# A graph network layer on one core: where TensorE and ScalarE do the block products between two batches of edges

**Profile.** How to read it: one execution, slowest core, us unless ns; L and a number is a source line. 1 busy time by engine, 2 the same in 40 slices (tenths; PEclk the granted TensorE clock), 3 DMA queues, 4 the chain that set the end, 5 groups by cost and what they waited for, 6 DMA issues and landing times.

```text
span 1560.6 us, 37667 instructions
## 1 busy us (share of the span) xinstructions
PE 1397.0 (90%) x10236; PEld 1043.9 (67%) x10236; DVE 1160.2 (74%) x4881; ACT 1107.3 (71%) x2709; POOL 1133.0 (73%) x1167
## 2 busy tenths in 40 slices
PE   3634999999999999999999999999999999999996
PEld 3533667777667677676777776767767777777774
DVE  5878677776777777777777777777777777777765
ACT  4936677777777777777777777777777777777764
POOL 7778777777777777777777777777777677777772
PEclk9965899999999999999999999999999999999997
DMA  8831122222222222222222222222222222222221
GB/s 215 228 84 43 52 57 66 63 64 57 62 61 57 63 60 56 64 58 62 61 60 59 60 60 59 61 61 59 59 61 60 59 61 62 60 59 63 63 60 37
DMA packets 96981, 105.95 MB, mean 68 GB/s; under 512 B 24262, under 2 KB 78266, under 8 KB 96778
## 3 DMA queue, kind: packets, MB, share of 16 engines
q0 software_dynamic: 37024, 75.90, 18.7%
q1 hardware_dynamic: 59754, 27.67, 6.4%
HBM read 90.66 MB, written 12.82 MB: 66 GB/s over the span
## 4 chain that ended last, share of the span: by engine, by line
PE 73%; DVE 12%; ACT 7%; issue 5%; DVEq 1%; POOL 1%; ACTq 1%; DMA 1%; SPq 0%; POOLq 0%
PE ps L713 33%; PE ps L702 15%; PE ps L691 10%; ACT blocks L874 5%; PE ps L660 2%; PE ps L683 2%; PE ps L646 2%; PE ps L661 1%; PE ps L665 1%; PE ps L610 1%; DVE ones_hot L1230 1%; PE ps L675 1%; DVE nodes L1274 1%; DVE nodes L1273 1%; DVE blocks L1178 1%
## 5 line engine op out<-in xcount | busy, mean ns | idle before, releaser
L539 POOL DMA_INDIRECT gh<-messages,idx x1093 | 1068.6, 978 | 379.0 <-issue 312.1
L874 ACT CAST blocks<-ps 128x396 f32 (+1 forms) x1512 | 774.8, 513 | 314.3 <-PE ps L702 205.9
L713 PE MATMUL ps<-mem,blocks 128*128 128x385 bf16 x3528 | 748.1, 328 | 0.0
L702 PE MATMUL ps<-ones_hot 128*128 128x396 bf16 (+1 forms) x1512 | 448.4, 334 | 68.9 <-ACT blocks L874 46.7
L713 PEld LDWEIGHTS ps<-mem,blocks 128*128 128x128 bf16 x3528 | 345.0, 98 | 185.1 <-issue 2.4
L1230 DVE TENSOR_SCALAR ones_hot<-iota_r,key 128x396 bf16<-128x396 f16 (+1 forms) x1512 | 462.6, 335 | 5.7 <-PE ps L702 5.1
L691 PEld LDWEIGHTS ps<-gh 128*128 128x128 f32 x2314 | 404.6, 195 | 57.8 <-DMA gh<-messages,idx 4.6
L691 PE MATMUL ps<-gh 128*128 128x64 f32 x2314 | 409.3, 261 | 3.7 <-DMA gh<-messages,idx 3.7
L702 PEld LDWEIGHTS ps<-ones_hot 128*128 128x128 bf16 x1512 | 169.0, 116 | 121.2 <-issue 61.0
L1229 DVE TENSOR_SCALAR ones_hot<-iota_l,idx 128x128 bf16<-128x128 bf16 x504 | 136.7, 271 | 2.6 <-PE ps L702 2.1
L1237 DVE TENSOR_TENSOR gh<-iota_n,key 128x320 f32<-128x320 f32 (+1 forms) x223 | 110.3, 495 | 2.4 <-issue 2.1
(11 more groups left out here) (201 smaller groups left out, 1525.4 us busy)
## 6 DMA issues: line engine op xcount, KB each, us to landing
gh<-messages,idx POOLq DMA_INDIRECT x1093, 3.3
nodes<-in_x_dram SPq DMA_DIRECT2D x95, 64.0 KB
out_dram<-nodes SPq DMA_DIRECT2D x95, 64.0 KB
mem<-in_x_dram SPq DMA_DIRECT2D x13, 448.0 KB
messages<-mem SPq DMA_DIRECT2D x12, 448.0 KB, 3.6
messages<-blocks SPq DMA_DIRECT2D x2, 448.0 KB, 3.1
mem<-in_x_dram,idx POOLq DMA_INDIRECT x54
gh<-in_src_dram SPq DMA_DIRECT2D x1, 768.0 KB
```

The costliest lines, as they stand in the source:

```text
L539: return nc.gpsimd.indirect_dma_start(out=gat[:, s % 4, k * D:(k + 1) * D], out_offset=None, in_=table, in_offset=bass.IndirectOffsetOnAxi ...
L702: nc.tensor.matmul(psA[b % 2][:, 0:n], low[:, j, :], R[:, b % NSEL, 0:n], start=True, stop=True).then_inc(built, 1)
L713: last = nc.tensor.matmul(psD, A[:, hi, 0:DCOL], parts[:, hi, 0:3 * D + 1], start=hi == 0, stop=hi == NT - 1)
L874: nc.scalar.copy(A[:, hi0:hi1, ds(at, DWIN)], psA[b % 2][:, 0:n].rearrange("p (i c) -> p i c", c=DWIN)).then_inc(taken, 1)
```

**Starting point.**

| what | value |
|---|---|
| time, median of 3 (lowest to highest) | 1560.92 us (1560.89 to 1562.37) |
| profiled execution: its time, its span | 1562.49 us, 1560.6 us |
| busy over the span: PE, DVE, ACT, POOL | 1397.0, 1160.2, 1107.3, 1133.0 us |
| busy in 400 to 800 us: PE, DVE, ACT, POOL | 379.64, 302.95, 296.61, 292.26 us |
| granted TensorE clock in 400 to 800 us | 1.00 |
| `build` matmuls, L702 | 1512, 334 ns each |
| `take_block` copies, L874 | 1512, 513 ns each |
| idle of PE ahead of L702 over the span | 68.9 us, of it 46.7 after ACT L874 |

**Task.**

```python
h = jnp.maximum(_layernorm(x), 0.0)
msg = jax.nn.relu(h[src] @ W1a.T) @ W1b.T
sums = jax.ops.segment_sum(msg, dst, num_segments=12500)
cnt = jax.ops.segment_sum(jnp.ones((212500, 1)), dst, num_segments=12500)
agg = layer_norm(sums / jnp.maximum(cnt, 1.0), ln1_g, ln1_b)
fx = layer_norm(h + (h - agg) * w, ln2_g, ln2_b)
out = jnp.concatenate([fx, agg], axis=1)
return x + jax.nn.relu(out @ W2a.T) @ W2b.T
```

**Modification.** The 42 block products of a batch were spread over 30 ticks, among them ticks 0, 1 and 2 of the batch in which they are applied. They are now spread over 27: the third part in ticks 3 to 11 of that batch, the first and second in ticks 13 to 21 and 22 to 30 of the batch before. TensorE's `build` calls move from behind the tile, node and raw steps of a tick to its head, and ScalarE's `take_block` calls too. Most node and raw steps move by one or two ticks, so that a tile of nodes holds its buffers for 20 ticks instead of 18; `add_dense` and `shift` move by one tick.

```diff
-                start[t] = max(start[t], start[t - 2] + 18)
+                start[t] = max(start[t], start[t - 2] + 20)
...
     build_at = {}
+    SPAN = (TICKS - 3) // 3
     for b in range(NBUILD):
         r, h, j = build_of(b)
-        p = begins(r - 1) + 14 + TICKS // 3 * h + TICKS // 3 * j // DN
+        p = (begins(r) + 3 if h == 2 else begins(r - 1) + 4 + SPAN * (h + 1)) + SPAN * j // DN
         build_at[p] = build_at.get(p, []) + [b]
...
                 for p in range(TICKS_ALL):
+                    for b in build_at.get(p, ()):
+                        build(b)
                     if p < END:
                         s, k = chunk_at[p]
...
-                        if o == 7:
+                        if o == 8:
                             turn_agg(t, q)
-                        if o == 12:
+                        if o == 13:
                             turn_fx(t, q)
-                        if o == 14:
+                        if o == 15:
                             hidden(t, q)
-                        if o == 16:
+                        if o == 17:
                             project(t, q)
                     g, o = raw_at(p)
-                    if o == 6:
+                    if o == 7:
                         turn_raw(g)
-                    if o == 8:
+                    if o == 10:
                         multiply_raw(g)
-                    for b in build_at.get(p, ()):
-                        build(b)
                     r, his = applies_at(p)
...
                 for p in range(TICKS_ALL):
+                    for block in build_at.get(p, ()):
+                        batch, h, j = build_of(block)
+                        if h == 0:
+                            columns[j] = column_of(batch, j)
+                        take_block(block, columns[j])
                     for t, o in nodes_at(p):
                         if o == 3:
...
-                        if o == 6:
+                        if o == 7:
                             scale_sum(*at)
-                        if o == 8:
+                        if o == 9:
                             scale_agg(*at)
-                        if o == 9:
+                        if o == 10:
                             std_mix(*at)
-                        if o == 11:
+                        if o == 12:
                             scale_mix(*at)
-                        if o == 13:
+                        if o == 14:
                             scale_fx(*at)
-                        if o == 15:
+                        if o == 16:
                             relu_hidden(*at)
                     g, o = raw_at(p)
                     if o == 3:
                         raw_std(g)
-                    if o == 5:
+                    if o == 6:
                         raw_h(g)
-                    if o == 7:
+                    if o == 8:
                         raw_keep(g)
-                    if o == 9:
+                    if o == 11:
                         raw_relu(g)
...
-                    for block in build_at.get(p, ()):
-                        batch, h, j = build_of(block)
-                        if h == 0:
-                            columns[j] = column_of(batch, j)
-                        take_block(block, columns[j])
...
-                            if p == combine_tick(r) + 4:
+                            if p == combine_tick(r) + 5:
                                 add_dense(r)
                                 shift(r)
...
-                            if o == 5:
+                            if o == 6:
                                 agg_norm(*at)
-                            if o == 6:
+                            if o == 7:
                                 weigh_h(*at)
-                            if o == 8:
+                            if o == 9:
                                 mix_stats(*at)
-                            if o == 10:
+                            if o == 11:
                                 mix_norm(*at)
-                            if o == 17:
+                            if o == 19:
                                 residual(*at)
                         g, o = raw_at(p)
-                        if o == 2:
+                        if o == 1:
                             raw_stats(g)
```

More of the change, by code:

```diff
@@ L146, in gnn_kernel @@
             if t > 1:
-                start[t] = max(start[t], start[t - 2] + 18)
+                start[t] = max(start[t], start[t - 2] + 20)
     T_LAST = begins(NP)
-    free = [start[t] + 18 for t in range(done[NP - 1] - 2, done[NP - 1])]
+    free = [start[t] + 20 for t in range(done[NP - 1] - 2, done[NP - 1])]
     free = dict(zip((done[NP - 1] % 2, 1 - done[NP - 1] % 2), free)) | {2: T_LAST, 3: T_LAST}
@@ L158, in gnn_kernel @@
         start[t] = max(free[lane[t]], after[t], start[t - 1] + 2)
-        free[lane[t]] = start[t] + 18
-    TICKS_ALL = start[NT - 1] + 19
+        free[lane[t]] = start[t] + 20
+    TICKS_ALL = start[NT - 1] + 21
     before = [None] * NT
@@ L164, in gnn_kernel @@
         before[t] = max((i for i in range(t) if lane[i] == lane[t]), default=None)
-        assert before[t] is None or start[t] >= start[before[t]] + 18
+        assert before[t] is None or start[t] >= start[before[t]] + 20
         assert t == 0 or start[t] > start[t - 1]
     def nodes_at(p):
-        return [(t, p - start[t]) for t in range(NT) if 0 <= p - start[t] < 19]
+        return [(t, p - start[t]) for t in range(NT) if 0 <= p - start[t] < 21]
     def sums_after(t):
@@ L1367, in _ @@
                             add_chunk(s - 1)
-                        if p == END:
-                            add_chunk(NS - 1)
                         for r in range(NP):
@@ L1377, in _ @@
                                 ready_spot(r)
+                        if p == END:
+                            add_chunk(NS - 1)
                         for t, o in nodes_at(p):
```

**Effect.** The kernel now needs 6.0% more time.

| | before | after |
|---|---|---|
| time, median | 1560.91 us | 1654.71 us (1653.29 to 1655.46, 4 runs) |
| ratio, 95% interval | | 1.060 (1.0582 to 1.0618) |
| span of the profiled execution | 1560.6 us | 1653.7 us |
| from one batch to the next, mean of 28 batches | 38.44 us | 41.02 us |
| granted TensorE clock, 400 to 800 us | 1.00 | 1.00 |

The change makes the kernel 94 us slower. 2.58 us more a batch times 36 batches is 93 us, so the loss lies in the batches and nearly evenly in all of them. Every engine did the same work.

A forecast was written before the change was run, and what follows sets the result against it. TensorE was taken to bound the batches; 44 us of removable waits, less 14 us of waits in denser ticks and some 2 us of longer node steps at the end, gave 28 us less, 1533 us, range 1512 to 1556 us.

The forecast's parts named there:

- TensorE bounds the batches: 400 to 800 us: TensorE 95% busy, most idle time ahead of block products; 32.8 us in about 24 batches, 1.37 a batch.
- Emptying ticks 0 to 2 of builds: Change of batch, ticks 0 to 3: waits ahead of builds removable, 1.23 us times 36 batches, 44 us.
- Builds at the head of the tick and copies ahead of node steps shield the pair from late node steps: Order within each tick: TensorE's builds and ScalarE's copies should be shielded from late node steps; no size given.
- 0.4 us a batch comes back as waits in the denser ticks: 42 copies in 27 ticks instead of 30, ScalarE idling some 0.2 us between successive copies: 14 us lost in all.
- The strongest way to a slower kernel: ScalarE can't keep up in 27 ticks; TensorE loses about 1.9 us a batch, not 1.37: 1580 us; slower's chance 0.13.

**Why the prediction was wrong.**

The prediction said 1533 us; the kernel took 1654.71 us, 94 us more than before. The main cause, with 57 of the 94 us: with ScalarE's block copies ahead of its node steps, each node step waits for the builds of its own tick and for up to two copies, and TensorE, which needs the result one tick later, stands still ahead of its own node steps. The three steps `turn_agg`, `turn_fx` and `hidden` rose from 1.74 to 4.83 us a batch, 3.09 us more, where the whole batch grew by 2.58. With nothing but ScalarE's copies put back behind its node steps the kernel took 1597.9 us, 57 us less. The 35 us that stay are about what the new spread of the builds costs by itself: alone it took the kernel before to 1595.09 us, 32 us more. Moving nothing but TensorE's node steps behind the applies of their tick brought the kernel to 1574.84 us, 80 of the 94 us back; putting TensorE's builds later while the copies stay ahead took it to 1808.3 us.

- TensorE bounds the batches, and most of its idle time stands ahead of builds: right, 95% busy, 32.8 us of waits in 24 batches, and the granted clock from 400 to 800 us is 1.00 before and after.
- Emptying ticks 0 to 2 of builds takes away 1.23 us of waits a batch, 44 us in all: this step failed. With the new spread alone the kernel took 1595.09 us, 32 us more. Ticks 0 to 4 became 0.81 us shorter with three builds fewer in them. At 0.17 us for a build that doesn't wait, the builds account for some 0.5 us, so about 0.3 us of waiting went and not 1.23. The waits of ticks 0 to 3 did go, but TensorE ran through the empty ticks and met the same partners at tick 4, where the distance ahead of the builds rose from 0.12 to 1.65 us: VectorE had just summed the old batch and was late, and ScalarE's copies stood behind a raw step that waited for VectorE. When VectorE made the one-hots of tick 4 ahead of that sum, the kernel with the new spread took 1580.28 us, about 15 of the 32 us less; how much of that is the one-hots and how much the raw step, which came earlier too, stays open. The wait had been measured where it showed, not what it was made of. A wait that comes from partners being behind moves with the work.
- Builds at the head of the tick and copies ahead of node steps shield the pair from late node steps: the shield is real. Between 579 and 1501 us the waits ahead of builds were 32.8 us before, 45.4 with the new spread alone and 19.0 with both orders changed too, and most of the wait at tick 4 is gone, 0.34 us of distance against 1.65. What the prediction left out is the other end of the exchange, the later node steps on ScalarE, which it put at nothing. This step failed too, and it is the larger one. Two of TensorE's node steps, `turn_fx` and `hidden`, had little slack before. Of 64 `turn_fx` products between 579 and 1501 us 33 started within 0.17 us of the end of ScalarE's result, the others 0.59 us or more behind it; in the changed kernel all 60 started within 0.15 us of it. Of the `hidden` products 33% started within 0.1 us of it before, and 87% after.
- 0.4 us a batch comes back as waits in the denser ticks: too small. With the spread alone the distance ahead of the builds of ticks 5 to 30 rose by 1.82 us a batch, of which three more builds explain 0.5. It stands mostly at the second tick of the first and of the second part's builds (ticks 14 and 23), where two builds follow two. ScalarE copies four blocks there at some 0.69 us each, 0.49 of it busy and 0.19 idle; that this is what makes TensorE wait there was not tried by itself.
- The strongest way to a slower kernel is a ScalarE that can't keep up in 27 ticks: the place was near, the mechanism not. ScalarE's busy share fell from 74% to 69%. It was late, and not full. With the same program for ScalarE and later node steps on TensorE the loss is nearly gone.

Before the change ScalarE did its node steps of a tick ahead of that tick's copies, so that they hung on TensorE's builds of the tick before. Now they hang on builds of their own tick, and TensorE's applies, tile and next builds are all that covers the copies. The Trainium skill, in "PSUM — Partial Sum Buffer", section "Engine vs sequencer instructions", states that the queues of ScalarE and VectorE are strict FIFO and that matmuls start and complete in program order. The trace of the changed kernel agrees: a square root whose input was there at 647.29 us started at 651.62 us, behind copies. VectorE waited at its place in its own order, and TensorE, one step of the chain later, at its own.

The orders alone cost 41 us, the spread alone 32 and both 94. The missing 21 us may come from more ticks with two copies ahead of a node step of ScalarE. By the schedule 15 ticks a batch hold two copies instead of 12, and a node step follows in 9.6 of them instead of 6.6. That fits the distances ahead of TensorE's four node steps, 5.58 us a batch against 4.13 with both orders changed and the old spread, but was not tried by itself.

**What to carry to other kernels.**

When engines run static orders, moving one kind of work to the head of a step delays all that it passes. List what is passed, and read for each how long its consumer starts after it, one by one and not only in the median: where half of the consumers start within 0.17 us, as here, whatever is put ahead of the producer is paid by the consumer. Gaps in a thinly filled stretch can be the lag of the partners, as they were here, and then emptying the stretch brings the engine to the next meeting earlier without making the partners faster. If a step must become later on one engine, move its consumer too: that alone was worth 80 us here.

**What the runs showed of the hardware.**

Two copies in a row on ScalarE, where the second waits for the semaphore of the first, start 0.69 us apart in the median with 0.49 us of work: 0.19 to 0.20 us of such a pair is idle, 361 times in 922 us of the changed kernel.

The distance to a matmul hung on the one before it: in both kernels a build or an apply that follows a tile's product (128x64 in f32) started 0.11 us after it, and a build, an apply or a tile's product that follows a build or an apply (384 to 396 columns in bf16) 0.17 us. With the builds at the head of the tick it is the apply that follows the tile's product, where it was the build before. So the distances ahead of applies fell by 1.13 us a batch, and the distances ahead of builds rose by 0.9; neither is a gain or a loss. Sums of distances by kind can be compared only where the order of the kinds is the same.
